# Second expert layer with one 32x32 array tile per expert and answers interleaved in word pairs

### What does this kernel compute?

```python
# x: (32, 224, 512), ctx_1024: (32, 750, 512), all fp32
x = x + tanh(g_xattn) * xattn(layernorm(x), ctx_1024, ...)   # cross attention
x = x + tanh(g_ffn) * ffn(layernorm(x), ...)

# ffn: DM 512, NEXPERTS 32, SETS 4, ESIZE 32; g = 32 tokens form a group (224 groups)
logits = einsum('bntd,des->bntes', grouped, Wc) + bc         # + a small tie breaker
perm = (logits == max(logits, over the group's tokens))      # one token per expert and set
permuted = einsum('bntd,bntes->bnesd', grouped, perm)
inner = relu(einsum('bnesd,esdf->bnesf', permuted, W1) + b1)
result_permuted = einsum('bnesf,esdf->bnesd', inner, W2) + b2
result = einsum('bnesd,bntes->bntd', result_permuted, perm)  # scatter to the tokens
```

### What was edited?

The 128 experts are dealt to the partition strips in another order (`(k r)` for `(r g)`), in W1, b1, W2 and the routing matrix. In the second layer the padded tile and GpSimd's work are gone: each expert is a matmul on a 32x32 tile of the array (input strip r, output strip q), 256 columns wide. A window is one half of the columns of a block; it has 8 sets of 16 such matmuls, each set into two PSUM banks. ScalarE copies two banks (1024 elements) at once and writes two experts' answers next to each other, word by word. VectorE transposes them to `answers`, where word pairs are kept, so the scatter reads every second word, 128 columns at a time, once for each of two quarters. There are three `answers` units, two `hid` and two `permR` buffers, the loop is unrolled, all four `x2_pairs` are loaded a window ahead, and W2 comes in 128 transfers and not 32.

```diff
-    w1_v = a["L0_ffn_W1"].rearrange("(r g) s (p t) f -> p r (g s) (t f)", r=4, t=DT)
+    w1_v = a["L0_ffn_W1"].rearrange("(k r) s (p t) f -> p r k s (t f)", r=4, t=DT)
...
-                    b1_v = a["L0_ffn_b1"].rearrange("(r g) s f -> r f (g s)", r=4)
+                    b1_v = a["L0_ffn_b1"].rearrange("(k r) s f -> r s f k", r=4)
                     for r in range(4):
-                        sp.dma_start(b1[r * F:(r + 1) * F, :], b1_v[r]).then_inc(b1_in, 16)
+                        for s in range(JB):
+                            sp.dma_start(b1[r * F:(r + 1) * F, s::JB], b1_v[r, s]).then_inc(b1_in, 16)
...
-                    src = ps[:, 4 + t % 4, 0:P // 2].bitcast(F16).rearrange("p (r k j) -> p r k j", r=4, j=JB)
-                    dst = perm[:, t, :].rearrange("p (k r j) -> p r k j", r=4, j=JB)
-                    dve.tensor_copy(dst, src).then_inc(perm_copied, 1)
+                    src = ps[:, 4 + t % 4, 0:P // 2].bitcast(F16)
+                    dve.tensor_copy(perm[:, t, :], src).then_inc(perm_copied, 1)
...
-    w2_v = a["L0_ffn_W2"].rearrange("(r g) s (q y t) f -> r q y (g s) (t f)", r=4, q=4, t=YT)
+    WINS = 2 * NBLK
+    SETS = 8
+    UNITS = 3
+    PAIRS = TB // P // 2
+    w2_v = a["L0_ffn_W2"].rearrange("(k r) s (q y t) f -> r q y k s (t f)", r=4, q=4, t=YT)
...
-        answers = sb("answers", [P, 2, GB, HW])
...
-        stage = sb("stage", [P, 2, NJ, QW])
...
+        stage = sb("stage", [P, 2, HW, 32])
+        answers = sb("answers", [P, UNITS, GB // 2, QW, 2])
+        w2_raw = [answers[:, u, :, :, :].rearrange("p a d b -> p (a d b)") for u in range(UNITS)]
+        w2_raw.append(stage[:, 1, 0:QW, :].rearrange("p d j -> p (d j)"))
...
+        hid = sb("hid", [P, 2, NJ, GB])
...
+        permR = sb("permR", [P, 2, TB], F32R)
...
+        W2_ORDER = [(0, 0), (1, 0), (0, 1), (1, 1), (2, 0), (3, 0), (2, 1), (3, 1)]
...
+                def load_w2(n):
+                    q, e = W2_ORDER[n]
                     for r in range(4):
-                        js = slice(half * NJ // 2, (half + 1) * NJ // 2)
-                        sp.dma_start(w2_raw[r * 32:(r + 1) * 32, q, js, :, :].rearrange("y j t f -> y j (t f)"),
-                                     w2_v[r, q, :, js, :]).then_inc(w2_in[2 * q + half], 16)
+                        for k in range(e, NJ // 4, 2):
+                            sp.dma_start(w2_raw[q][r * 32:(r + 1) * 32, k, :, :, :].rearrange("y s t f -> y s (t f)"),
+                                         w2_v[r, q, :, k, :, :]).then_inc(w2_in[n], 16)
...
+                load_w2(0)
...
+                for n in range(2, 8):
+                    load_w2(n)
+                for i in range(PAIRS - 1):
+                    load_x2(0, i)
+                sp.wait_ge(b2_low, 1)
+                load_x2(0, PAIRS - 1)
+                for w in range(WINS):
+                    k = w // 2
+                    if w % 2 == 0 and k + 1 < NBLK:
+                        if k >= 1:
+                            sp.wait_ge(down, SETS * w)
+                        load_hidden(k + 1)
+                        sp.wait_ge(perm_cast, k + 1)
+                        load_choices(k + 1)
...
-                        sp.wait_ge(added, ev(pair(k, h, i), 1))
-                        sp.dma_start(rows(out_v, k, h, i), x2[:, i, :, :]).then_inc(x2_out[i], 16)
...
+                        sp.wait_ge(added, PAIRS * w + i + 1)
+                        sp.dma_start(rows(out_v, w, i), x2[:, i, :, :]).then_inc(x2_out[i], 16)
+                    if w + 1 < WINS:
+                        for i in range(PAIRS):
+                            sp.wait_ge(x2_out[i], 16 * (w + 1))
+                            load_x2(w + 1, i)
+                for i in range(PAIRS):
+                    sp.wait_ge(x2_out[i], 16 * WINS)
...
-                        pool.tensor_tensor(wide[:, at, :, :], hid[:, at, :].unsqueeze(2).broadcast_to([P, JG, 4, GB]),
-                                           pieces[:, :].unsqueeze(1).unsqueeze(3).broadcast_to([P, JG, 4, GB]), ALU.mult).then_inc(wide_made, 1)
...
-                            act.activation(stage[:, q % 2, g * JG:(g + 1) * JG, :], ps[:, g % RING, :].rearrange("p (j d) -> p j d", j=JG),
-                                           ACT.Copy).then_inc(staged, 1)
...
+                def cast(k):
+                    act.wait_ge(choices_in, 16 * (k + 1))
+                    if k >= 2:
+                        act.wait_ge(summed, PAIRS * 2 * (k - 1))
+                    act.activation(permR[:, k % 2, :], choices[:, :], ACT.Copy).then_inc(perm_cast, 1)
+                cast(0)
+                for w in range(WINS):
+                    for n in range(SETS):
+                        e, sp2, rp = n // 4, n // 2 % 2, n % 2
+                        act.wait_ge(down, SETS * w + n + 1)
+                        if n == 0 and w == 1:
+                            act.wait_ge(w2_turned, 8)
+                        if n == 0 and w >= 2:
+                            act.wait_ge(turned, 2 * (w - 1))
+                        dst = stage[:, w % 2, :, :].rearrange("p d (e r c s) -> p e c r d s", e=2, r=4, c=2)
+                        act.activation(dst[:, e, sp2, 2 * rp:2 * rp + 2, :, :],
+                                       ps[:, 2 * rp:2 * rp + 2, :].rearrange("p b (s d) -> p b d s", s=2),
+                                       ACT.Copy).then_inc(staged, 1)
+                    if w % 2 == 1 and w // 2 + 1 < NBLK:
+                        cast(w // 2 + 1)
...
+                def turn_w2(n):
+                    q, e = W2_ORDER[n]
+                    dve.wait_ge(w2_in[n], 16 * 16)
+                    for k in range(e, NJ // 4, 2):
+                        ins = dve.transpose(w2T_v[:, k, :, q * QW:(q + 1) * QW].rearrange("p s (y t) -> p s t y", t=YT),
+                                            w2_raw[q][:, k, :, :, :])
+                    ins.then_inc(w2_turned, 1)
+                def turn(w, dh):
+                    if dh == 0:
+                        dve.wait_ge(staged, SETS * (w + 1))
+                    u = 2 * w + dh
+                    if u >= UNITS:
+                        if dh == 0:
+                            dve.wait_ge(summed, PAIRS * (w - 1))
+                        else:
+                            dve.wait_ge(first_half, w)
+                    dve.transpose(answers[:, u % UNITS, :, :, :].rearrange("p a d b -> p d a b"),
+                                  stage[:, w % 2, dh * QW:(dh + 1) * QW, :].rearrange("p d (a b) -> p d a b", b=2)).then_inc(turned, 1)
+                def add(w):
+                    for i in range(PAIRS):
+                        dve.wait_ge(summed, PAIRS * w + i + 1)
+                        dve.wait_ge(x2_in[i], 16 * (w + 1))
+                        xt = x2[:, i, :, :]
+                        dve.scalar_tensor_tensor(xt, sum_bank(i), gate[:, 0:1], xt, ALU.mult, ALU.add).then_inc(added, 1)
...
-                                  stage[:, q % 2, :, :].rearrange("p j d -> p d j")).then_inc(turned, 1)
...
+                for w in range(WINS):
+                    turn(w, 0)
+                    if w == 0:
+                        turn_w2(4)
+                        turn_w2(5)
+                    if w >= 1:
+                        add(w - 1)
+                    turn(w, 1)
+                    if w == 0:
+                        turn_w2(6)
+                        turn_w2(7)
+                add(WINS - 1)
...
-                            mm = pe.matmul(ps[:, g % RING, i * QW:(i + 1) * QW], wide[:, j, :, :].rearrange("p r n -> p (r n)"),
-                                           w2T[:, j, q * QW:(q + 1) * QW], start=True, stop=True)
+                def downs(w, ns):
+                    k, h = w // 2, w % 2
+                    for n in ns:
+                        e, sp2, rp = n // 4, n // 2 % 2, n % 2
+                        if w < 2 and n % 4 == 0:
+                            pe.wait_ge(w2_turned, 4 * w + 2 * e + 2)
+                        if h == 0 and n == 0:
+                            pe.wait_ge(hid_in[k % 2], 16 * (k // 2 + 1))
+                        at = SETS * w + n
+                        if at >= 2:
+                            pe.wait_ge(staged, at - 1)
+                        for o in range(2):
+                            for q in range(4):
+                                for r in (2 * rp, 2 * rp + 1):
+                                    j = q * 8 + e * 4 + sp2 * 2 + o
+                                    rs = slice(32 * r, 32 * r + 32)
+                                    mm = pe.matmul(ps[32 * q:32 * q + 32, r, o * HW:(o + 1) * HW],
+                                                   hid[rs, k % 2, j, :], w2T[rs, j, h * HW:(h + 1) * HW], start=True, stop=True)
                         mm.then_inc(down, 1)
...
-                            pe.wait_ge(added, ev(pair(k, h, i) - PAIRS, 1))
+                        if w >= 1:
...
-                            acc = sum_bank(i)[:, o, :]
```

(125 more changed lines are left out.)

82 lines of the change are left out of this document (18 added, 64 removed).

### Where does the old version spend its time?

How to read it: one execution, slowest core, us unless ns; L and a number is a source line. 1 busy time by engine, 2 the same in 40 slices (tenths; PEclk the granted TensorE clock), 3 DMA queues, 4 the chain that set the end, 5 groups by cost and what they waited for, 6 DMA issues and landing times. The chain is left out here.

```text
span 1970.2 us, 42752 instructions
## 1 busy us (share of the span) xinstructions
PE 1836.2 (93%) x16576; PEld 1625.4 (82%) x16576; DVE 1271.6 (65%) x2088; ACT 736.1 (37%) x1459; POOL 507.3 (26%) x545
## 2 busy tenths in 40 slices
PE   8999999999999999999999999994798858999997
PEld 6889999999999999999999989983677656777775
DVE  4666666666766666676666666743243378777776
ACT  2333433343434343443344333421243422343342
POOL 0242223322332233222422242313143011111110
PEclk9999999999999999999999999996899979999998
DMA  5122322232123222322222122107822292333333
GB/s 187 51 75 94 107 70 68 89 106 79 68 85 105 84 68 81 104 89 68 78 101 96 68 74 96 64 19 205 225 65 65 63 208 68 89 105 94 103 95 116
DMA packets 173460, 185.98 MB, mean 94 GB/s; under 512 B 42656, under 2 KB 137376, under 8 KB 169248
## 3 DMA queue, kind: packets, MB, share of 16 engines
q1 hardware_dynamic: 173376, 184.74, 31.2%
HBM read 135.16 MB, written 49.55 MB: 94 GB/s over the span
## 5 line engine op out<-in xcount | busy, mean ns | idle before, releaser
L479 POOL TENSOR_TENSOR ctxL<-ctx_raw,ctxH 125x512 fp32r<-125x512 f32 x192 | 253.5, 1355 | 36.6 <-ACT ctxH L567 36.6
L1340 DVE STREAM_TRANSPOSE answers<-stage 128x4096 f32<-128x4096 f32 x28 | 230.1, 8329 | 17.7 <-ACT stage L1304 17.6
L1385 PE MATMUL ps_down<-w2T,hidden_wide 128*128 128x128 f32 x1792 | 211.8, 282 | 30.7 <-DVE w2T L1321 21.3
L1385 PEld LDWEIGHTS ps_down<-w2T,hidden_wide 128*128 128x128 f32 x1792 | 208.6, 197 | 36.8 <-DVE w2T L1321 23.9
L727 PE MATMUL ps<-probsTL,ctxH 125*128 125x224 f32 x768 | 216.4, 282 | 0.0
L1304 ACT ACTIVATE stage<-ps_down 128x512 f32<-128x512 f32 x224 | 132.2, 597 | 213.6 <-PE ps_down L1385 199.1
L729 PE MATMUL ps<-probsTH,ctxH 125*128 125x224 f32 x768 | 210.8, 274 | 0.0
L728 PE MATMUL ps<-probsTH,ctxL 125*128 125x224 f32 x768 | 210.1, 274 | 0.0
L495 ACT ACTIVATE probs<-ps,exp_shift 128x750 f32<-128x750 f32 x64 | 56.7, 886 | 403.8 <-DVE exp_shift L600 403.8
L472 POOL TENSOR_TENSOR x<-x,out_bias_row 128x512 f32<-128x512 f32 x64 | 81.2, 1290 | 452.1 <-DMA x<-in_x 444.0
L727 PE MATMUL ps<-ctxTL,atH 128*96 128x376 f32 (+1 forms) x512 | 172.6, 337 | 0.9 <-DVE x L637 0.9
(11 more groups left out here) (140 smaller groups left out, 4150.2 us busy)
## 6 DMA issues: line engine op xcount, KB each, us to landing
ctx_raw<-in_ctx SPq DMA_DIRECT2D x32, 1500.0 KB
x_pairs<-x_scratch SPq DMA_DIRECT2D x56, 256.0 KB, 3.4
out<-x_pairs SPq DMA_DIRECT2D x56, 256.0 KB, 2.5
tok<-halves_scratch SPq DMA_DIRECT2D x3, 3584.0 KB, 28.8
xn<-in_x SPq DMA_DIRECT2D x32, 256.0 KB, 3.2
x<-in_x SPq DMA_DIRECT2D x32, 256.0 KB, 4.3
x_scratch<-x SPq DMA_DIRECT2D x32, 256.0 KB, 2.0
halves_scratch<-token_halves SPq DMA_DIRECT2D x32, 256.0 KB, 2.9
```

The source lines that it names most:

```text
L479: pool.tensor_tensor(ctxL[:, c, :], ctx_raw[1 - par][:, c, :], ctxH[:, c, :].bitcast(F32), ALU.subtract).then_inc(ctx_low, 1)
L1340: dve.transpose(answers[:, q // 2, :, at].rearrange("p n d -> p d n"), stage[:, q % 2, :, :].rearrange("p j d -> p d j")).then_inc(turned, 1)
L1385: mm = pe.matmul(ps[:, g % RING, i * QW:(i + 1) * QW], wide[:, j, :, :].rearrange("p r n -> p (r n)"), w2T[:, j, q * QW:(q + 1) * QW], sta ...
```

### How fast was the old version?

| what | us |
|---|---|
| median of 3 runs | 1969.33 (1968.81 to 1974.33) |
| span of the profiled execution | 1970.2 |
| first load of W2 issued in `experts_down` | at 1572.62 |
| L1340, transposes of answers, 28 | 230.1 busy, 8.33 each |
| L1385, matmuls with padded hidden features, 1792 instructions | 211.8 busy |
| L1304, ScalarE copies of PSUM, 224 | 132.2 busy, 0.60 each |
| L1348, gated adds | 0.75 each, four per half block |
| 1750 to 1800: PE, DVE, ACT busy of 50 us | 46.23, 38.97, 19.61 |

### Faster or slower?

The kernel now needs 4.8% less time.

The kernel after takes 1875.62 us (median of 4 runs, 1873.06 to 1875.71) against 1969.62 us before. The ratio is 0.9516, with a 95% interval of 0.9503 to 0.9530: 94 us less, twice the 47 us that were forecast. The profiled execution spans 1871.0 us; before it was 1970.2 us.

What follows compares the result with a forecast made beforehand. TensorE (about 19 us) and VectorE (19.6 us) would hold the second layer's period at 20 to 20.5 us: 13 steps some 55 us less, start charged 10, net about 47 less; 1922 us, 1885 to 1965 in 8 cases of 10.

Steps and rivals of the forecast that it cites:

- TensorE and VectorE both pace the old loop, TensorE first: Second expert layer before: half block about 24.5 us, TensorE 22.6 us plus about 2 us of waits, VectorE close behind.
- the period of 20 us: Second layer after: TensorE about 19 us, VectorE 19.6 us, so period 20 to 20.5 us; 13 steps some 55 us less.
- the transposes stay at 8.3 us, unless pairs help: VectorE, second layer: two transposes 16.6 us plus 3 us of adds; if word pairs help, period falls nearer to 18 us.
- 35 to 45 ns for an instruction of the product, 9 to 11.5 us: TensorE's W2 product: 256 instructions per half block; first layer's 55 ns halved at best by row sharing, slowed by ScalarE's bank handback.
- biases 3.5 us, scatter 5 us: TensorE per half block: biases stay near 3.5 us, scatter in twice as many half-width pieces near 5 us.
- the start gives back 10 us: Second layer's start: W2 loads go from 32 to 128, maybe issue-limited; second window waits for the last; charged 10 us.
- The strongest way to be slower: Second layer: row groups don't overlap, product 55 ns (14 us), scatter 7 us, period 25 us, kernel near 1985 us; slower 0.10.

### Why the direction was right and the time was not

**The main cause.** The product of the hidden features with W2 costs TensorE 6.9 us a half block (a window of the new kernel) and not 14.6. The padded form spent 128 instructions of 114 ns; the new one spends 256 of 27 ns at full clock, each on a 32x32 piece of the array, and several pieces work at the same time. With the product done twice (17.4 us a half block) and all else new, the kernel took 1977.4 us, TensorE had no gap, and the whole gain of 94 us was gone. Scaled to the old product's 14.6 us this gives an estimate of 1938 us, so about 62 us of the 94 hang on the product's cost.

**Forecast: TensorE and VectorE both pace the old loop, TensorE first.** Right. TensorE's work fell from 22.6 to 13.0 us a half block, VectorE's from 19.6 to 11.6. The 13 periods between the first and the last pair of transposes fell from 321.9 to 230.9 us.

**The step that failed: the period of 20 us.** The forecast priced the new loop at 19 us for TensorE and 19.6 for VectorE, so that either alone would hold the period near 20. Both prices were too high, and the middle windows took 16.5 us. With either of them right the time would, by estimate, have been near the forecast of 1922 us. An estimate with transposes of 8.4 us on VectorE (19.5 us a window, 1.8 more than in a run whose transposes took 7.5 us and the kernel 1901.5 us, 13 times) is 1925 us; one with 19 us of TensorE's work (4.3 us less than in the run with the product done twice, 14 times) is 1917 us. The three points that follow are these terms.

**Forecast: the transposes stay at 8.3 us, unless pairs help.** They fell to 4.44 us. It needs both halves of the new layout: with single words written the transpose took 7.46 us and the kernel 1901.5 us; with words 1,024 bytes apart read it took 7.50 us and the kernel 1904.3 us; with both it took 8.39. The forecast named the chance that pairs help and put the period "nearer to 18" for it, but the likeliest case went without. The Trainium skill ("SBUF — State Buffer", Door 1) states that SBUF has 16-byte lines, and that at least two accesses must fall in the same line for full rate. The runs agree in direction: 1.08 ns an element with pairs and together (4.44 us / 4096), 1.82 with one side broken, 2.05 with both. The transposes of W2 in the kernel after, which read words that lie together and write words 16 bytes apart, took 3.79 us for 2048 elements, 1.85 ns each: 16 bytes from word to word were already too far for the full rate.

**Forecast: 35 to 45 ns for an instruction of the product, 9 to 11.5 us.** Mis-sized: it measured 27 ns and 6.9 us. The forecast took it from the nearest row, 55 ns with four pieces of the array side by side, and halved that at best. An estimate from the padded product shows what was left out: it spends 114 ns on 128 columns, 0.89 ns a column, so 224 columns shared four ways give 50 ns, near the 55 of that row, and 256 columns shared eight ways (two input strips, four output strips) give 29 ns, near the 27 measured. The Trainium skill ("TensorEngine Tiling (Array Packing)", Key Properties) says that different tiles can load weights and multiply in parallel; the trace agrees: instructions of 256 columns start 27 ns apart on the pieces, where those of 128 columns on the whole array started 114 ns apart. Ordered strip by strip the product still took 34 ns where 54 was expected, so how many pieces share the work, and how, is open.

**Forecast: biases 3.5 us, scatter 5 us.** Mis-sized as well: 2.1 and 4.0. The forecast took the biases' 0.43 us a tile from a row in which they alternate with the scatter. Sixteen in a row need 2.1 us. Put back tile by tile, bias and scatter of a tile took 0.80 us, 2.3 us more a half block, and the kernel 1902.7 us. Most of these 27 us came from three windows and the end at half clock, with a tile at 1.31 us; at full clock the windows averaged hardly more than in the kernel after. The Trainium skill ("TensorEngine Tiling (Array Packing)", Key Properties) says that a change of tiling mode drains TensorE; the trace agrees, with the second bias matmul of a tile starting 0.22 us after the first where in a row it is 0.12.

**Forecast: the start gives back 10 us.** Too small by half. The forecast shortened 13 periods alike and then charged the start. Counted that way the start cost 20 us: the first turned pair came 6.8 us later after the first load of W2, and the period behind it was 4.8 us longer in place of 8.5 shorter. Its reason was right: the 128 loads were limited by their issue (about 0.5 us each, 67.7 us in all against 41.3), and the second window waited for the last of them. Two gains that were not forecast hid this, by luck: the second layer began 3.4 us earlier, and the end gave 11.5 us, with the shorter transpose, and four adds in place of eight, with x loaded a window ahead. (The forecast's own sum, 55 less 10, is 45 us and not 47.)

**The strongest way to be slower,** a product of 55 ns an instruction, 14 us a half block, with a period of 25 us and 1985 us in the end, did not come. With the product done twice, 17.4 us a half block, the period was 23.3 us and the kernel still took 1977.4 us, 0.4% more than before, because the start lost more than the 10 us charged: the second pair of transposes ended 121.3 us after the first load of W2, where it was 87.8.

**What kept the gain from being larger.** TensorE's work of 13.0 us would fit 13.8 us windows, and every second window has that length. Five others took 18.0 to 20.5 us, because the next block's hidden features came 2.6 to 4.1 us late and TensorE then ran at half clock for most of its next 128 instructions (3.03 us for 64, not 1.72). Together these five are 30 us longer than short ones. It was read from the trace; no run removed it. It also fits with the run that ordered the product strip by strip (all matmuls of one input strip, then all of the other), in which 1.8 us more of TensorE's work in each window changed nothing (1874.5 us): four of its five waits were 0.6 to 2.1 us, the 64 instructions behind each of them took 2.2 us as at full clock, and those windows took 16.7 to 17.1 us. The slower start, 20 us, is the other part.

The parts don't add up one by one. Undone alone, the product's cost is worth about 62 us, the transposes 26 to 29, the order of the biases 27, most of it by way of the clock; each was undone with the others in place. Where TensorE was the limit, longer transposes cost nothing in the middle windows. With the product done twice, both sides of the transposes strided and the biases tile by tile the kernel took 2020.0 us, 50 more than before; no run shows that the buffers and earlier loads by themselves shortened it.

### What carries over to other kernels?

Before taking a packed matmul's price from a row, ask how many pieces that row had at work, and whether it alternates with another shape: when twice as many can work the price can halve (55 ns with four, 27 with eight here), and matmuls of one shape are cheaper in a row. When two engines pace a loop together, price both, and look at the layout on both sides of a VectorE transpose: strided words on either side cost 3 us of 7.5 here. A change of layout deserves its own case with its own period in the forecast, not a clause. A charge for a slower start has to cover the second window too, if that window waits for the last load.

### What did the runs show of the hardware that was not expected?

- An fp32 VectorE transpose of 128x4096 took 4.44 us when it read words that lie together and wrote pairs, 7.46 to 7.50 us when either side went by single distant words, and 8.39 us when both did.
- A 32x32 fp32 matmul of 256 columns cost 27 ns an instruction at full clock with eight pieces alternating, and 32 to 34 ns with each matmul done twice in a row on its piece. Reading every second word of the moving operand hardly slowed the 128x32 scatter: 31 ns for 128 columns.
- ScalarE's copy of 1024 elements from PSUM took 1.13 us writing pairs 128 bytes apart and 1.02 us writing in a row.
- A wait of 3.6 us in TensorE was followed by a stretch at 1.2 GHz, with a window mean of 0.83; after one of 1.7 us the clock stayed at 1.00. With the biases tile by tile the same level came behind waits of 0.56 and 0.34 us, so the length of the last wait alone does not tell.
